# Scores of linear attention as four 32-column products in place of one 128-column product

**Profile.** One profiled execution on the slowest core, in us unless ns is written; L12 is line 12 of the kernel. 1 busy time (PEld: TensorE's weight loads), 2 busy tenths in 40 slices (PEclk: granted clock), 3 DMA queues, 4 the chain that ended last, 5 costly groups with the idle time before them and its releaser, 6 DMA issues. The chain is left out here.

```text
span 4930.0 us, 69114 instructions
## 1 busy us (share of the span) xinstructions
PE 4683.2 (95%) x23784; PEld 3627.7 (74%) x23784; DVE 2840.9 (58%) x3927; ACT 2168.4 (44%) x3927; POOL 1254.8 (25%) x1030
## 2 busy tenths in 40 slices
PE   8999999999999999999999999589989999998968
PEld 7888888888888888888888888456546646654623
DVE  3354454454454544544544543289589859958975
ACT  3343333333333333433433433056466656646665
POOL 2342442433433424414424333000020020002003
PEclk9999999999999999999999999899999999999979
DMA  6675685676676766756856765867457646745513
GB/s 187 214 276 194 223 284 191 234 259 203 232 245 216 253 210 217 272 194 222 288 189 238 262 205 194 283 217 249 139 178 231 203 144 217 247 142 175 186 49 121
DMA packets 486656, 1045.45 MB, mean 212 GB/s; under 512 B 40625, under 2 KB 94513, under 8 KB 484017
## 3 DMA queue, kind: packets, MB, share of 16 engines
q1 hardware_dynamic: 486320, 1040.99, 63.1%
HBM read 665.02 MB, written 375.82 MB: 211 GB/s over the span
## 5 line engine op out<-in xcount | busy, mean ns | idle before, releaser
L804 POOL TENSOR_TENSOR toeplitz<-taps 128x512 f32<-128x512 f32 x768 | 920.3, 1225 | 913.1 <-PE bank L480 822.0
L480 PEld LDWEIGHTS bank<-toeplitz,columns 128*128 128x128 f32 x8192 | 955.5, 192 | 14.0
L480 PE MATMUL bank<-toeplitz,columns 128*128 128x128 f32 x8192 | 956.6, 275 | 0.0
L391 PE MATMUL bank<-x_hi,w_hi 128*128 128x512 f32 x1536 | 611.6, 398 | 20.6 <-DVE x_lo L652 20.4
L393 PE MATMUL bank<-x_lo,w_hi 128*128 128x512 f32 x1536 | 601.0, 391 | 0.0
L1469 POOL TENSOR_TENSOR centred<-centred,x_out 128x512 f32<-128x512 f32 x128 | 164.8, 1323 | 1708.9 <-ACT centred L1276 1708.9
L392 PE MATMUL bank<-x_hi,w_lo 128*128 128x512 f32 x1536 | 599.2, 390 | 0.0
L1134 PE MATMUL bank<-edge,w_branch 128*128 128x512 f32 x1024 | 480.3, 618 | 87.9 <-ACT edge L1227 87.9
L1120 PE MATMUL bank<-att_hi,w_proj_hi 128*128 128x512 f32 x1024 | 435.6, 425 | 64.8 <-DMA att_lo<-att_dram 52.9
L470 PE MATMUL bank<-loaded,toeplitz 128*128 128x256 f32 x2048 | 486.7, 380 | 8.5 <-POOL toeplitz L804 8.5
L652 DVE TENSOR_TENSOR x_lo<-x_sb,x_hi 128x1536 fp32r<-128x1536 f32 x128 | 251.7, 1966 | 407.5 <-ACT x_hi L526 407.5
(11 more groups left out here) (123 smaller groups left out, 6932.0 us busy)
## 6 DMA issues: line engine op xcount, KB each, us to landing
x_sb<-in_x_tiled SPq DMA_DIRECT2D x128, 1024.0 KB, 6.2
loaded<-tiles_dram SPq DMA_DIRECT2D x256, 433.5 KB, 5.7
tiles_dram<-tiles SPq DMA_DIRECT2D x112, 867.0 KB, 7.5
inverse<-inverse_dram SPq DMA_DIRECT2D x256, 256.0 KB, 7.9
att_dram<-out_hi SPq DMA_DIRECT2D x256, 256.0 KB, 4.2
att_dram<-out_lo SPq DMA_DIRECT2D x256, 256.0 KB, 5.7
att_hi<-att_dram SPq DMA_DIRECT2D x64, 1024.0 KB, 7.5
att_lo<-att_dram SPq DMA_DIRECT2D x64, 1024.0 KB, 10.1
```

The source lines that it names most:

```text
L391: nc.tensor.matmul(banks[t][:, :], wh, xh, start=(k == 0), stop=False)
L480: last = nc.tensor.matmul(bank[:, v * M:(v + 1) * M], columns[:, h % 2, t - T_K, v + b, a * HT:(a + TO) * HT], w[:, t, d, :], start=(d == ...
L804: last = nc.gpsimd.tensor_tensor(toeplitz[:, h % 2, t, :].rearrange("p (d o r) -> p d o r", o=HD, r=PL), tap, point, ALU.mult)
```

**Old kernel.**

| what | value |
|---|---|
| median of 3 runs | 4936.77 us (4929.07 to 4938.14) |
| profiled execution, its own time | 4931.79 us |
| its span in the profile | 4930.0 us |
| TensorE matmul busy | 4683.2 us, 95% of the span |
| weight load busy | 3627.7 us, 74% |
| VectorE, ScalarE, GpSimd busy | 58%, 44%, 25% |
| granted clock over the span | 0.98 |

**Reference program.**

```python
value_pad = jnp.concatenate([value, jnp.ones_like(value[:, :, :1])], axis=2)
scores = jnp.einsum('bhdn,bhen->bhde', value_pad, key_)   # per head: 9 x 8, summed over N = 4096 positions
out = jnp.einsum('bhde,bhen->bhdn', scores, query)
out = out[:, :, :-1] / (out[:, :, -1:] + EPS)
out = out.reshape(B, -1, H, W).astype(qkv_all.dtype)
y = lax.conv_general_dilated(out, proj_kernel, (1, 1), 'VALID', dimension_numbers=DN)
```

**Change tried.** The 128 stationary key columns become four groups of 32, each for four heads, and each group has its own product into 32 partitions of the same score bank, at the column offset of the group in the array. Only the group's 32 values and a column of ones move: 33 columns, kept side by side in groups of 33. VectorE's one masking operation over 128 x 128 becomes four over 32 x 32, and the rest of the masked tile is zeroed once at the start.

```diff
--- before.py
+++ after.py
@@ -61,6 +61,9 @@
         def sem(name):
             return ctx.enter_context(nc.semaphore(name))
 
+        QUADS = 4
+        QD = P // QUADS
+        QH = QD // HD
         XR, LR, TB, LATE, LT, OR = 2, 4, 4, 4, 2, 4
 
         with nc.sbuf_tensor("x_sb", [P, XR, KT, CH], F32) as x_sb:
@@ -78,9 +81,9 @@
         relu_q = sb("relu_q", [P, PL, TT])
         relu_c = sb("relu_c", [P, PL, TT])
         key_t = sb("key_t", [P, 2, 4, P])
-        value_t = sb("value_t", [P, 2, 4, P + 1])
+        value_t = sb("value_t", [P, 2, 4 * QUADS, QD + 1])
         ckey_t = sb("ckey_t", [P, HV * PL, P])
-        cvalue_t = sb("cvalue_t", [P, HV * PL, P + 1])
+        cvalue_t = sb("cvalue_t", [P, HV * PL, QUADS, QD + 1])
         loaded = sb("loaded", [P, LR, 3, TN])
         columns = sb("columns", [P, 2, 2, HV + 1, TG * HT])
         toeplitz = sb("toeplitz", [P, 2, 3, len(SHIFTS) * M])
@@ -407,8 +410,10 @@
                     pe.wait_ge(key_t_ready, NCH * it + j + 1)
                     pe.wait_ge(value_t_ready, NCH * it + j + 1)
                     for n in range(4):
-                        last = nc.tensor.matmul(SCORE_BANK[:, 0:P + 1], key_t[:, j % 2, n, :], value_t[:, j % 2, n, :],
-                                                start=(j == 0 and n == 0), stop=(j == NCH - 1 and n == 3))
+                        for i in range(QUADS):
+                            last = nc.tensor.matmul(SCORE_BANK[i * QD:(i + 1) * QD, 0:QD + 1], key_t[:, j % 2, n, i * QD:(i + 1) * QD],
+                                                    value_t[:, j % 2, QUADS * n + i, :],
+                                                    start=(j == 0 and n == 0), stop=(j == NCH - 1 and n == 3), tile_position=(0, i * QD))
                     last.then_inc(chunk_scored, 1)
 
                 def turn_scores(it, half):
@@ -498,8 +503,10 @@
                         pe.wait_ge(cevac[t], SH * (it + 1))
                     pe.wait_ge(w_out_ready, START + 2 * it + 1)
                     for n in range(HV * PL):
-                        last = nc.tensor.matmul(SCORE_BANK[:, 0:P + 1], ckey_t[:, n, :], cvalue_t[:, n, :],
-                                                start=(n == 0), stop=(n == HV * PL - 1))
+                        for i in range(QUADS):
+                            last = nc.tensor.matmul(SCORE_BANK[i * QD:(i + 1) * QD, 0:QD + 1], ckey_t[:, n, i * QD:(i + 1) * QD],
+                                                    cvalue_t[:, n, i, :],
+                                                    start=(n == 0), stop=(n == HV * PL - 1), tile_position=(0, i * QD))
                     last.then_inc(scores_ready, 1)
 
                 def first():
@@ -545,7 +552,7 @@
                 def value_by_position(it, j):
                     act.wait_ge(turned, NCH * it + j + 1)
                     act.wait_ge(chunk_scored, NCH * it + max(j - 1, 0))
-                    copy(value_t[:, j % 2, :, 0:P], VALUE_BANK[:, :].rearrange("p (n m) -> p n m", m=P)).then_inc(value_t_ready, 1)
+                    copy(value_t[:, j % 2, :, 0:QD], VALUE_BANK[:, :].rearrange("p (n m) -> p n m", m=QD)).then_inc(value_t_ready, 1)
 
                 def scores_to_mix(it, half):
                     act.wait_ge(score_turned, 2 * it + half + 1)
@@ -599,7 +606,7 @@
                         if not last and h == SH - 2:
                             round_x(it + 1, 0)
                         act.wait_ge(head_done, SH * it + h + 1)
-                        to = cvalue_t[:, :, h * HD:(h + 1) * HD].rearrange("p (s r) o -> p s r o", s=HV)
+                        to = cvalue_t[:, :, h // QH, h % QH * HD:(h % QH + 1) * HD].rearrange("p (s r) o -> p s r o", s=HV)
                         copy(to, CONV_BANKS[T_V][h % 2][:, 0:HV * M].rearrange("p (s o r) -> p s r o", o=HD, r=PL)).then_inc(cevac[T_V], 1)
 
                 def first():
@@ -637,15 +644,18 @@
                         dve.wait_ge(scores_ready, it + 1)
                     else:
                         dve.wait_ge(chunk_scored, NCH * (it + 1))
-                    nc.vector.tensor_copy(key_sum[:, :], SCORE_BANK[:, P:P + 1]).then_inc(key_sum_ready, 1)
+                    nc.vector.tensor_copy(key_sum[:, :], SCORE_BANK[:, QD:QD + 1]).then_inc(key_sum_ready, 1)
                     dve.wait_ge(key_sum_ready, 2 * it + half + 1)
                     dve.wait_ge(den_evac, START + 2 * it + half)
                     nc.vector.tensor_scalar(score_d[:, P - SH:P], mask[:, :], key_sum[:, 0:1], None,
                                             ALU.mult).then_inc(sums_placed, 1)
                     dve.wait_ge(score_turned, 2 * it + half)
-                    nc.vector.tensor_tensor(score_n[:, :].rearrange("p (h d) -> p h d", d=HD),
-                                            SCORE_BANK[:, 0:P].rearrange("p (h d) -> p h d", d=HD),
-                                            mask[:, :, None].to_broadcast([P, SH, HD]), ALU.mult).then_inc(scores_masked, 1)
+                    for i in range(QUADS):
+                        of = slice(i * QD, (i + 1) * QD)
+                        last = nc.vector.tensor_tensor(score_n[of, of].rearrange("p (h d) -> p h d", d=HD),
+                                                       SCORE_BANK[of, 0:QD].rearrange("p (h d) -> p h d", d=HD),
+                                                       mask[of, i * QH:(i + 1) * QH, None].to_broadcast([QD, QH, HD]), ALU.mult)
+                    last.then_inc(scores_masked, 1)
 
                 def split_x(it, j):
                     dve.wait_ge(x_rounded, 2 * NCH * it + 2 * j + 2)
@@ -753,6 +763,7 @@
                     for s in (divided, w_out_ready, den_evac):
                         dve.sem_inc(s, START)
                     nc.vector.memset(score_d[:, :], 0.0)
+                    nc.vector.memset(score_n[:, :], 0.0)
                     nc.vector.memset(relu_c[:, 0:KT, 0:W2], 0.0).then_inc(zeroed, 1)
                     split_weights(0)
                     split_x(0, 0)
@@ -762,8 +773,8 @@
                     nc.vector.reciprocal(scale_row[:, :], out_sb[:, 1, :]).then_inc(bn_inverted, 1)
                     dve.wait_ge(bn_inverted, 1)
                     nc.vector.tensor_tensor(scale_row[:, :], scale_row[:, :], out_sb[:, 0, :], ALU.mult).then_inc(bn_inverted, 1)
-                    nc.vector.memset(value_t[:, :, :, P:P + 1], 1.0)
-                    nc.vector.memset(cvalue_t[:, :, P:P + 1], 1.0).then_inc(cleared, 1)
+                    nc.vector.memset(value_t[:, :, :, QD:QD + 1], 1.0)
+                    nc.vector.memset(cvalue_t[:, :, :, QD:QD + 1], 1.0).then_inc(cleared, 1)
                     dve.wait_ge(cleared, 3)
                     dve.wait_ge(const_loaded, 32)
                     plain(0, None)
```

**Forecast.** The prediction took TensorE to bound layer 0. Faster scores saved 74 us and entering and leaving the narrow form cost 23 us, given as net about 48 us less: 4889 us, range 4810 to 5030 us.

**Effect.** Run time stayed within half a per cent, down by 0.24%.

The kernel after the change takes 4924.53 us (median of 20 runs, 4915.56 to 4931.72) against 4936.54 us for the kernel before (20 runs, 4927.04 to 4943.90): a ratio of 0.9976, with a 95% interval of 0.9970 to 0.9983. It is faster by 12 us, a quarter of the 48 us that were forecast. The profiled execution, the fastest of the 20, has a span of 4913.8 us, 16.2 us shorter than that of before.

The account below looks back on a forecast made before the run.

Parts of the forecast that it names:

- TensorE bounds the attention: In layer 0, TensorE is busy 60.00 and 59.48 of 60 us, so the scores' pace counts in full.
- Four narrow pairs would take 80 ns: In both halves' scores, four narrow instructions take 80 ns against 116 for one before, saving 2048 x 36 ns = 74 us.
- The sum: Over the scores of both halves, 74 us saved by pace against 23 us for the narrow form; net about 48 us less.
- Entering and leaving the narrow form: Around score groups, array latency of 158 ns may show once in each of 144 groups, costing 23 us.
- The way to the slower side: Score pairs not following in under 50 ns: quad 200 ns, 172 us more, about 5132 us; slower by over 0.2%: 0.40.

**Why the prediction had the direction right and the size wrong.**

The change replaced each of 2048 score matmul instructions by four narrow ones, and the forecast was 48 us less (4889 us); measured were 12 us less (4924.5 us against 4936.5).

- *TensorE bounds the attention, so the scores' pace counts in full.* Right in the main. With the 512 instructions of the convolution scores cut into two bursts, so that TensorE ran dry in one iteration of 16 only, the shorter scores moved the end of the kernel by 108 us (4828.4 against 4936.0 us).
- *Four narrow pairs would take 80 ns, between 31 ns side by side and 125 ns one after the other.* Mis-sized: they run side by side almost fully. 128 of them took 1.29 us, the last one being 198 ns long, so (1290 - 198) / 127 = 8.6 ns each and 34 ns for four, against 116 ns for the one before. The sum priced the gain of the scores at 74 us; at 34 ns it would have been 2048 x 82 = 168 us. The Trainium skill, "TensorEngine Tiling (Array Packing)", section "Key Properties", says that different tiles can run weight loads and matmuls in parallel, and the trace agrees. The Trainium skill, on the same page, section "Instruction Overhead", gives each matmul about 60 cycles of overhead; the 8.6 ns here are about 21 cycles of 2.4 GHz, and the measurement decides.
- *Entering and leaving the narrow form costs 158 ns in each of 144 groups, 23 us.* About right in sum. In the plain half the first narrow instruction came 318 ns behind a projection in place of 233, and the next wide one 127 ns behind the last narrow one, which otherwise would hold TensorE for 7 ns: 85 + 120 = 205 ns. In the convolution half the two made about 240 ns. The groups are 128 and not 144, since the last two chunks' scores follow each other: 112 x 205 + 16 x 240 ns = 27 us.
- *Pace and entering are the only terms of the sum; TensorE's supply of instructions is put at nothing, without a reason.* This step failed, and the missing term is the main cause of the small result. The convolution scores became 512 instructions in a row. In 14 of the 16 iterations TensorE used up the first 311 in 1.31 us and then ran dry (in the first and the last iteration after 410 and 478). It gets its instructions by DMA in packets of 16 KB, about 256 each, and it stood still until the next came: from one start to the next 4.93 us in the mean of the iterations, 79 us in all. Towards the end of the pause or just behind it the granted clock fell to 0.5 for 3.4 or 6.8 us each time, which cost the plain half that follows 1.2 us, 15 times, 18 us. With the same instructions in two bursts of 256, 8 us apart, the pause was gone in 15 iterations and the kernel took 4828.4 us, 96 us less; in its last iteration, where the two bursts stood back to back, the pause was 4.90 us as before. With the change in the convolution half alone the kernel took 4965.9 us, 30 us more than the kernel before; in the plain half alone, where a burst is 64 instructions, or 128 at the end, 4890.8 us.
- *The sum as it measured.* Without the pause the plain half gains 2.9 us an iteration and the convolution scores, which took 7.16 us before and 7.78 with the pause in them, 7.16 - (7.78 - 4.93) = 4.3 us, 115 us in all. 79 us of pause and 18 us of low clock leave 18; the spans of the two traces differ by 16, the medians by 12. Of the 168 us of pure pace, the 53 that are not among these 115 are the 27 of entering and leaving, 8 of new waiting for the copies of the values (7.4 us in 15 iterations), 5 of turning and mixing next to the scores, and 13 that the runs don't tell apart.
- *Luck in the direction.* Two errors nearly cancelled: the pace was underpriced by 168 - 74 = 94 us, and the pause, 97 us with its clock, was left out. And the two terms of the sum, 74 - 23, make 51 us, of which the forecast took 48 without saying why.
- *Why the packet is late.* With the 2 MB load of relu_c moved behind the scores, the pause was 2.26 us in the mean and the kernel took 4871.3 us. So somewhat more than half of the pause is the load in front of the packet, and the rest comes with no other DMA traffic at all; 1.4 us of it lie behind the end of the packet, and no run shows what for. The Trainium skill, "Runtime: NRT & Kernel Launch", section "Instruction fetch mechanics", says that instructions come in 16 KiB blocks of 256, the next one fetched while the current one runs; the trace agrees (packets of 16 KB, 255 instructions in the mean from one to the next). The same section of the Trainium skill says that the fetch is hidden since the sequencer issues more slowly than the blocks come; here, at 4.2 ns an instruction, it was not hidden.
- *The way to the slower side* was that a pair of load and matmul could not follow the last in under 50 ns. It did so in 8.6 ns. What nearly brought the slower side about was the supply of instructions: no row of the kernel before has a burst of small ones, and its page names the queue that brings them only with 0.3% of the DMA.

**What to carry to other kernels.**

Where one product is split into many narrow ones, count the instructions in a row as well as their pace. Here a packet holds about 256; the next one let TensorE stand for 2.3 us even with the DMA queues empty, and for 4.9 us with a 2 MB load in front, so 512 at 4.3 ns each (8.6 ns a pair) ran dry and 256 with 8 us of long matmuls behind them did not. A new idle time called "issue" on TensorE, after the same number of instructions in every pass of a loop, was the sign of it. Put long matmuls between bursts and keep large loads from being issued just ahead of one, and price a pause together with what it does to the granted clock behind it.

**What the runs showed of the hardware.**

- Four column groups of 32 work side by side in float32: 8.6 ns for a load and a matmul of 33 columns, where a load and a matmul of 128 to 129 columns take 116 ns.
- The weight loads of the narrow instructions do not hold them up: they are 0.11 us long each in the trace, at a start-to-start time of 7 ns (the median), so by these records some 15 of them overlap. The Trainium skill, "TensorE: Matmul & The Clock Gate", section "The mechanism", lets a weight load go ahead of running matmuls where it goes to another row group or into the background weights; here all tiles use the same 128 rows, so of the two only the second can fit; that it is the reason is not shown.
- A pause of 4.5 to 5.9 us, start to start, brought the granted clock down in every iteration, for 3.4 or 6.8 us; one of 2.0 to 2.9 us did so in 5 iterations of 16.
- A burst of 512 narrow instructions ran dry after 311, 410 or 478 of them in the whole change, and after 282, 311 or 350 with the change in the convolution half alone: always between 256 and 512. A burst of 256 did not run dry.
